# Turned maxima in the projections' bank; the scores' ring with 16 uses a unit

**Profiler page.** The page is one execution under the profiler, slowest core; times in us unless marked ns, Lnnn a source line. Parts: engine busy times, 40 slices in busy tenths (PEclk is TensorE's granted clock), DMA queues, the critical chain, the costliest instruction groups (busy, mean ns, idle before and its releaser), DMA issues.

```text
span 711.2 us, 13953 instructions
## 1 busy us (share of the span) xinstructions
PE 685.9 (96%) x4269; PEld 414.5 (58%) x4269; DVE 480.6 (68%) x902; ACT 448.5 (63%) x857; POOL 276.4 (39%) x247
## 2 busy tenths in 40 slices
PE   8899999999999999999999999999999999999997
PEld 7644354444444444445444444433388999999996
DVE  4487978888888797887888878787234355535410
ACT  3325777677768767777776877776854554455442
POOL 6582072052225207306213421300065466655653
PEclk9857999999999999999999999999999999999999
DMA  5745321222112221222212221110000000000001
GB/s 194 197 89 190 83 55 47 53 60 67 47 45 58 65 57 45 48 64 57 56 45 49 67 64 47 46 47 3 1 1 1 30 31 29 0 29 29 29 0 60
DMA packets 25144, 38.94 MB, mean 55 GB/s; under 512 B 6646, under 2 KB 10012, under 8 KB 25116
## 3 DMA queue, kind: packets, MB, share of 16 engines
q1 hardware_dynamic: 22812, 32.55, 18.0%
q10 hardware_dynamic: 2304, 6.03, 2.3%
HBM read 8.67 MB, written 4.19 MB: 18 GB/s over the span
## 4 chain that ended last, share of the span: by engine, by line
PE 80%; DVE 12%; issue 5%; ACT 1%; POOL 1%; SPq 1%; DVEq 0%; DMA 0%; POOLq 0%; ACTq 0%
PE work L974 13%; PE pv L1041 13%; PE scores L974 13%; PE shifted L1077 12%; PE scores L1059 9%; DVE neg_max L872 8%; PE shifted L1284 6%; PE pv L1284 3%; PE scores L1284 3%; PE work L1030 2%; PE scores L987 1%; PE work L992 1%; DVE stats L724 1%; DVE resid L762 1%; PE work L1013 1%
## 5 line engine op out<-in xcount | busy, mean ns | idle before, releaser
L872 DVE TENSOR_REDUCE neg_max<-scores 128x1 f32<-128x512 f32 x512 | 328.2, 682 | 84.5 <-PE scores L1059 82.3
L607 ACT ACTIVATE probs<-shifted 128x512 f32<-128x512 f32 x504 | 279.6, 599 | 77.6 <-PE shifted L1077 75.0
L1059 PE MATMUL scores<-k_stack,q_stack 48*128 48x512 f32 x512 | 201.9, 475 | 13.1 <-DVE neg_max L872 11.2
L1077 PE MATMUL shifted<-q_stack,k_stack 50*128 50x512 f32 x504 | 195.3, 459 | 0.1
L1077 PEld LDWEIGHTS shifted<-q_stack,k_stack 50*128 50x128 f32 x504 | 80.8, 186 | 126.3 <-ACT probs L607 106.1
L1041 PE MATMUL pv<-probs,v_ones 128*32 128x512 f32 x1024 | 137.3, 608 | 0.3 <-ACT probs L607 0.2
L502 POOL TENSOR_TENSOR q_stack<-probs,q_stack 128x512 fp32r<-128x512 f32 x64 | 82.8, 1298 | 102.8 <-ACT probs L701 97.7
L1059 PEld LDWEIGHTS scores<-k_stack,q_stack 48*128 48x128 f32 x512 | 82.7, 192 | 36.3 <-DVE neg_max L872 32.0
L698 ACT ACTIVATE q_stack<-scores,b_now 128x512 fp32r<-128x512 f32 x64 | 44.1, 690 | 86.8 <-PE scores L974 86.8
L367 POOL TENSOR_TENSOR rstd<-mean_var,eps 128x4 f32<-128x4 f32 x16 | 3.2, 201 | 168.6 <-DVE mean_var L730 168.6
L739 DVE TENSOR_SCALAR xhat<-resid,mean_var,rstd 128x256 f32 (+1 forms) x36 | 36.6, 1079 | 25.0 <-POOL rstd L369 25.0
(11 more groups left out here) (202 smaller groups left out, 1133.6 us busy)
## 6 DMA issues: line engine op xcount, KB each, us to landing
q_stack<-q_hi SPq DMA_DIRECT2D x128, 64.0 KB, 2.2
k_stack<-k_hi SPq DMA_DIRECT2D x124, 64.0 KB, 2.2
q_stack<-q_lo SPq DMA_DIRECT2D x64, 64.0 KB, 2.2
k_stack<-k_lo SPq DMA_DIRECT2D x64, 64.0 KB, 2.2
out_dram<-resid ACTq DMA_DIRECT2D x8, 512.0 KB, 2.6
resid<-in_x_dram SPq DMA_DIRECT2D x1, 3072.0 KB, 10.2
probs<-in_L_cond_w_dram SPq DMA_DIRECT2D x2, 1024.0 KB, 7.2
resid<-in_x_dram ACTq DMA_DIRECT2D x1, 512.0 KB, 3.6
```

The source lines that it names most:

```text
L607: act.activation(probs[:, kt % 2, h, :], bank[:, :], ACT.Exp, scale=float(HD) ** -0.5).then_inc(exp_ok, 1)
L872: dve.tensor_reduce(neg_max[:, g % 2, col:col + 1], score_bank(g, t)[:, :], AX.X, ALU.max, negate=True).then_inc(max_ok, 1)
L1059: pe.matmul(score_bank(g, t)[:, :], q_stack[rows, g, pair, P * qt:P * qt + P], k_stack[rows, g, pair, :], start=True, stop=True).then_inc( ...
L1077: pe.matmul(shifted_bank(i, slot, t)[:, :], k_stack[rows, slot, pair, P * kt:P * kt + P], q_stack[rows, slot, pair, :], start=True, stop=T ...
```

**Timings so far.**

| | before |
|---|---|
| median of 3 runs | 713.3 us (712.89 to 713.62) |
| profiled execution | 713.03 us, its span 711.2 us |
| PE (TensorE matmul) busy | 685.9 us, 96% |
| DVE (VectorE) busy | 480.6 us, 68% |
| ACT (ScalarE) busy | 448.5 us, 63% |
| POOL (GpSimd) busy | 276.4 us, 39% |
| 180 to 240 us: PE, DVE, ACT busy | 58.76, 49.82, 44.16 us of 60.00 |
| chain that ended last | PE 80%, DVE 12%, issue 5%, ACT 1% |

**Computes.**

```python
xn = _layernorm(x, ln1_w, ln1_b)
shift_a, scale_a = jnp.split(t_emb @ wt_attn + bt_attn, 2, axis=-1)
xn = _modulate(xn, shift_a, scale_a)              # xn * (1 + scale) + shift
q, k, v = (split_heads(xn @ w + b) for w, b in ((wq, bq), (wk, bk), (wv, bv)))
scores = jnp.einsum('bhqd,bhkd->bhqk', q, k) / math.sqrt(hd)
attn = jax.nn.softmax(scores, axis=-1)
out = jnp.einsum('bhqk,bhkd->bhqd', attn, v).transpose(0, 2, 1, 3).reshape(B, S, D)
x = residual + (out @ wo + bo)
xn = _modulate(_layernorm(x, ln2_w, ln2_b), shift_f, scale_f)   # from wt_ffn
x = x + (gelu(xn @ w1 + b1) @ w2 + b2)
```

**Modification.** The turned maxima go to `work` (16 partitions by 128) instead of taking one turn in the ring of the three `scores` banks. The ring then has 16 uses a unit instead of 17, with the same order as `shifted`: three banks in turn, bent at the last two tiles of a batch. `turn_max` waits for the reader of the last use of `work`, and stands behind `sum_values` of tile 2 in TensorE's order. VectorE takes the low part (`take_max`) in front of the maximum of tile 2, no longer behind it, and TensorE waits for it at t == 4, ahead of the next use of `work`.

```diff
--- before.py
+++ after.py
@@ -187,15 +187,22 @@
             if not isinstance(value, int) or value > 0:
                 eng.wait_ge(s, value)
 
-        ITEMS, MAX_ITEM = TILES + 1, 3
+        def in_turn(unit, t):
+
+            m = TILES * unit + t
+            return {TILES * UB - 2: 0, TILES * UB - 1: 2}.get(m, m % 3)
+
+        def age(unit, t):
+
+            m = TILES * unit + t
+            return next(k for k in range(1, 5)
+                        if in_turn((m - k) // TILES % UB, (m - k) % TILES) == in_turn(unit, t))
 
         def score_bank(g, t):
 
-            return scores[(ITEMS * g + t + (t >= MAX_ITEM)) % 3]
-
-        def max_bank(g):
-
-            return scores[(ITEMS * g + MAX_ITEM) % 3][0:TILES, 0:P]
+            return scores[in_turn(g, t)]
+
+        turned_max = work[0:TILES, 0:P]
 
         def shifted_ring(i):
 
@@ -205,14 +212,7 @@
 
             if not live(i, B):
                 return shifted_ring(i)[t % 4]
-            m = TILES * unit + t
-            return shifted[{TILES * UB - 2: 0, TILES * UB - 1: 2}.get(m, m % 3)]
-
-        def shifted_age(unit, t):
-
-            m = TILES * unit + t
-            return next(k for k in range(1, 5) if shifted_bank(0, (m - k) // TILES % UB, (m - k) % TILES)
-                        is shifted_bank(0, unit, t))
+            return shifted[in_turn(unit, t)]
 
         def steps(i):
 
@@ -595,7 +595,7 @@
                             if live(s - 2, UNITS):
                                 wait(act, max_in[g % 2], (16 * (s - 2 + 2 - g % 2)) if isinstance(s, int)
                                      else 64 * i + 16 * (g - g % 2))
-                            act.copy(m_hi[:, :], max_bank(g)).then_inc(m_hi_ok, 1)
+                            act.copy(m_hi[:, :], turned_max).then_inc(m_hi_ok, 1)
                         if live(s - LAG, UNITS):
                             u = s - LAG
                             wait(act, shifted_ok, TILES * u + t + 1)
@@ -761,9 +761,10 @@
                 r = resid[:, one(b), 2 * half:2 * half + 2, :].rearrange("p b t d -> p (b t) d")
                 dve.tensor_tensor(r, work[:, :].rearrange("p (t d) -> p t d", t=2), r, ALU.add).then_inc(x1_ok, 1)
 
-            def take_max(u, g):
+            def take_max(u):
+
                 wait(dve, m_hi_ok, u + 1)
-                dve.tensor_tensor(m_lo[:, :], max_bank(g), m_hi[:, :].bitcast(F32),
+                dve.tensor_tensor(m_lo[:, :], turned_max, m_hi[:, :].bitcast(F32),
                                   ALU.subtract).then_inc(m_lo_ok, 1)
 
             def take_pv(u, unit, b):
@@ -862,6 +863,8 @@
                 for g in range(steps(i)):
                     s = UB * i + g
                     for t in range(TILES):
+                        if t == 2 and live(s - 1, UNITS):
+                            take_max(s - 1)
                         if live(s, UNITS):
                             if (g, t) == (0, 7) and live(i + 1, B) and not (isinstance(i, int) and i == 0):
                                 wait(dve, bn_ok, i + 2)
@@ -878,8 +881,6 @@
                                 add_modulation_bias(1, pv, MOD)
                             if (g, t) == (0, 11):
                                 take_value_bias()
-                        if t == 2 and live(s - 1, UNITS):
-                            take_max(s - 1, g)
                         if g in (0, 2) and t in (1, 5) and live(i - 1, B):
                             take_pv(UB * (i - 1) + g + t // 4, g + t // 4, i - 1)
                         if live(i + 1, B) and not (isinstance(i, int) and i == 0):
@@ -1020,9 +1021,22 @@
                                    [parts(wqkv["o"], ALL, c, ALL) for c in range(C)])
                 last.then_inc(wo_mm, 1)
 
-            def turn_max(u, slot, g):
-                wait(pe, max_ok, TILES * (u + 1) + int(live(u + 1, UNITS)))
-                pe.transpose(max_bank(g), neg_max[:, slot, :], ident[:, :]).then_inc(max_turned, 1)
+            def turn_max(i, g, u):
+
+                if g == 0:
+                    wait(pe, attn_ok, UB * i - 3)
+                elif g == 1:
+                    wait(pe, v_next_ok, 2 * i + 1)
+                elif g == 2 and live(i - 1, B):
+                    wait(pe, attn_ok, UB * i - 1)
+                elif g == 2:
+                    wait(pe, xm_lo_ok, 2 * i + 4)
+                elif live(i - 1, B):
+                    wait(pe, at_lo_ok, 2 * i - 1)
+                else:
+                    wait(pe, qk_ok, 4 * i + 6)
+                wait(pe, max_ok, TILES * (u + 1))
+                pe.transpose(turned_max, neg_max[:, (g + 1) % 2, :], ident[:, :]).then_inc(max_turned, 1)
 
             def turn_pv(u):
                 wait(pe, pv_sb_ok, u + 1)
@@ -1046,14 +1060,7 @@
                 if t == 0:
                     wait(pe, stack_in[g % 2], 192 * (s // 2 + 1) if isinstance(s, int)
                          else 384 * i + 192 * (g // 2 + 1))
-                if t < MAX_ITEM:
-                    wait(pe, max_ok, TILES * s - ((1, 0, 0) if g == 0 else (2, 1, 0))[t])
-                elif t < MAX_ITEM + 2:
-                    wait(pe, max_ok, TILES * s + t - 1)
-                elif t == MAX_ITEM + 2:
-                    wait(pe, m_lo_ok, s)
-                else:
-                    wait(pe, max_ok, TILES * s + t - 3 + 1)
+                wait(pe, max_ok, TILES * s + t + 1 - age(g, t))
                 e, pair, qt, _ = score_tile(t)
                 rows = slice(HALF * e, HALF * e + K_A)
                 pe.matmul(score_bank(g, t)[:, :], q_stack[rows, g, pair, P * qt:P * qt + P],
@@ -1067,7 +1074,7 @@
                 if t == 3 and not live(i, B):
                     wait(pe, max_ok, TILES * UNITS)
                 if live(i, B):
-                    wait(pe, exp_ok, TILES * u + t + 1 - shifted_age(slot, t))
+                    wait(pe, exp_ok, TILES * u + t + 1 - age(slot, t))
                 elif g == 0 and t < 4:
                     wait(pe, exp_ok, TILES * u - (t == 0))
                 else:
@@ -1096,6 +1103,8 @@
                                 pe.wait_ge(v_next_ok, 2)
                                 pe.wait_ge(w_lo_ok, 2)
                                 pe.wait_ge(bias_ok, 2)
+                        if t == 4 and live(s - 1, UNITS):
+                            wait(pe, m_lo_ok, s)
                         if t % 2 == 0:
                             project(i, g, t)
                         if g in (0, 2) and t in (0, 4) and live(i - 1, B):
@@ -1120,10 +1129,10 @@
                             wait(pe, attn_ok, UB * B - 2)
                             wait(pe, ym_lo_ok, int(t == 4))
                             turn_y(0, int(t == 4), work)
-                        if t == 2 and live(s - 1, UNITS):
-                            turn_max(s - 1, (g + 1) % 2, g)
                         if t == 2 and live(s - 3, UNITS):
                             sum_values(s - 3, (g + 1) % UB, T - 1, i if g == 3 else i - 1)
+                        if t == 2 and live(s - 1, UNITS):
+                            turn_max(i, g, s - 1)
                         if t in (6, 10, 14) and live(s - LAG, UNITS):
                             sum_values(s - LAG, (g + LAG) % UB, (t - 6) // G, i if g >= LAG else i - 1)
```

**Outcome.** The edit cost 2.6% of the run time.

The changed kernel takes 731.0 us (median of 4 runs, 729.5 to 733.7) against 713.1 us before: ratio 1.0255, 95% interval 1.0223 to 1.0287, slower by 17.9 us. The profiled execution took 729.52 us, its span is 727.7 us against 711.2.

What follows compares the result with a forecast made beforehand. TensorE's program order was taken to bound the kernel (busy 58.76 of 60 us). About 2.0 us a batch, 14 us over seven batches, less 3 us of removed waits, made 11 us more: 724 us, 8 times in 10 between 711 and 733.

Steps and rivals of the forecast that it cites:

- The sum: Over the attention batches: about 2.0 us a batch, 14 us over seven, less 3 us of removed waits: 11 us more.
- TensorE's turn of pv would start 0.7 us later: In a batch's first and third unit, ScalarE's later copy of pv makes TensorE's turn of pv start 0.7 us later.
- each new stall is paid in full: Where the change acts, TensorE is busy 58.76 of 60 us, so any new stall of it costs its full length.
- VectorE would wait about 0.8 us for the rounding: At tile 2, VectorE waits about 0.8 us for ScalarE's rounding, with the score ready, as the low part stands in front.
- the other two units lose 0.3 us each: Transpose behind 1.06 us of value sums, low part needed before the projection at tile 4: estimated 0.3 us each.
- 3 us of waits are removed: Of the scores' waits for maxima, at most about 9 us removable, 3 us go that no new stall covers.
- The other side: At the turn of pv, scores 3 and 4 fill the stall, removed waits are kept: 707 us; faster by over 0.2%: 0.17.

**Why the prediction came out as it did.**

The forecast was 724 us with a range of 711 to 733; measured were 731.0, slower by 17.9 us where 11 were forecast. The direction and the place were right. The sum was too small, one of its terms was left at nothing, and several misses inside it cancelled.

The main cause of the 17.9 us: the turned maxima come later, and in their program order two engines stand behind them with work that TensorE needs soon. ScalarE copies pv behind the rounding of the maxima, VectorE reduces tile 2 behind their low part. With the copy in front of the rounding and the low part behind the maximum of tile 2, and with bank, place of the turn and ring as changed, the kernel took 717.5 us: 13.5 of the 17.9 us came back. In a batch in which the clock of TensorE did not fall, 0.91 of 1.42 us came back (59.97, 59.06 and 58.55 us a batch). The 13.5 us hold more than that: of the 12.6 us between the two profiled executions, 5.3 are this gain in six batches, 1.1 the last batch of attention, 1.5 lie before the fourth turn of the maxima (mean clock 0.80 against 0.82), and 4.8 in two places where the changed kernel's clock was lower (2.7 in one batch, 2.1 behind the last turn of the maxima). Either order alone gave less: the copy first 3.7 us, the low part behind the maximum 7.2.

- **That TensorE's turn of pv would start 0.7 us later, twice a batch, and that each new stall is paid in full.** The stall was as forecast: 0.70 and 0.71 us in the timelines, 16 waits of 11.7 us in all. That it is paid in full was wrong: with the copy moved in front alone, the kernel won 3.7 us, and nothing in a batch with full clock (59.96 against 59.97 us). There it gave 0.29 us in the first and third units, where two stalls of 0.7 went, and cost 0.30 in the second, where the low part now came too late for the projection. With VectorE's low part behind its maximum as well, the copy's place gave 0.68 in the first and third units, so VectorE's delay had hidden a part of it.
- **That VectorE would wait about 0.8 us for the rounding with the score of tile 2 ready.** It did, 23.9 us in 32 waits. The forecast named this wait and gave it no price of its own. This is the step that failed: taking the low part behind the maximum again brought the wait to 3.8 us and the time down by 7.2 (0.53 a batch with full clock). VectorE was busy 49.8 of 60 us before; in the first unit the late maximum of tile 2 delayed that of tile 3, whose bank the score of tile 6 needs.
- **That the other two units lose 0.3 us each.** In the fourth, the turn of the maxima waited 2.5 us in 7 times (0.36) for the low part of the attention. The second had no wait at its turn and lost nothing of its own: from its turn to the third unit's it took 0.28 us more than before (13.50 against 13.22), and the wait at the third unit's turn is 0.29. Missing in the forecast was a wait at the turn itself in the first and third units, 5.1 us in 15 times: the division that frees the bank ends just behind the value sums. These waits are still there with both orders moved, and that kernel still takes 4.6 us more than the one before (717.5 - 712.9). How much of the 4.6 each of them makes was not isolated.
- **That 3 us of waits are removed.** The scores' waits for maxima fell from 11.2 to 7.1 us. But with the low part behind the maximum the kernel took 722.3 us with 17 uses of the ring a unit and 723.8 with 16, and a batch with full clock 59.53 and 59.44. The removed waits were no gain that can be measured. The ring of 16 pays only where the maximum of tile 2 is late: with the low part in front, going back to 17 cost 20.3 us. The forecast also put tile 5 among those that meet a bank used two tiles before; these are tiles 3 and 4 only, and tile 5 took the bank of the turned maxima.
- **The other side, in which scores 3 and 4 run early, fill the stall and bring 707 us.** TensorE did run both early and still waited 0.7 us.
- **The sum: 2.0 us a batch, 14 in seven batches, less 3.** That is 1.6 us a batch net. A batch with full clock grew by 1.42 (59.97 against 58.55), and from the fourth turn of the maxima to the last, seven batches, the time grew by 13.4 us, 10.7 without the 2.7 of the batch in which the clock fell. That this is near the forecast 11 is luck: the copy's stalls were priced too high, and against that the 3 us of removed waits were not gained, and VectorE's wait and the wait at the turn had no price. What the forecast had at nothing besides lies outside these batches, in the clock and at the ends: 2.7 us in one batch (62.68 us) in which the clock fell; 2.0 from the span's start to the fourth turn (85.36 against 83.39); 1.1 behind the last turn (223.22 against 222.08), where the clock was 0.91 in the first 20 us against 1.00 before. With nothing but the turn put behind the value sums the start took 85.18 us, at the same mean clock of 0.80, so most of its 2.0 us come with that place. These parts make the 16.5 us between the profiled executions; the profiled one of the changed kernel was the fastest of four.

Program order is what ties these waits together: in one unit the value sums ended at 234.67 us, and from then on the copy of pv was free to go, but ScalarE stood idle in front of the rounding until 235.35, 1.20 us in all. The Trainium skill ("TensorE: Matmul & The Clock Gate", section "Architectural detail: the array is 16× 32×32, not 1× 128×128") says that the queues of ScalarE and VectorE are strictly first in, first out. The trace agrees: moving the copy in the program, and nothing else, took its 11.7 us of waits to 0.8.

Step by step from the kernel before, by medians: the turn of the maxima behind the sums alone, 3.35 us (716.1); with the bank and its waits as well, 6.1 more (722.3); with the ring of 16, 1.5 more (723.8, the intervals just touch); with the low part in front, 7.2 more (731.0). In a batch with full clock the same steps are 0.22, 0.76, -0.09 and 0.53 us. So the 1.5 us of the ring of 16 are no finding.

**What to carry to other kernels.**

Before a result is moved to a buffer that has other readers, look at every engine's program order behind the instruction that reads it: an engine that stands in line with free work behind a late operand passes the delay on. Price each such line by itself, and expect that delays of equal length that run at the same time hide one another, and that a new order has a price elsewhere: a stall that is taken away alone may give back nothing. Compare a stretch in which the clock is the same, as a median can hold more than the change. A ring with fewer uses shows its worth only against the order that it is run with: the same step from 17 to 16 uses was worth 20 us in one order and nothing that can be measured in the other.

**What the runs showed of the hardware.**

The changed kernel ran at a lower mean clock of TensorE than the one before, and its clock fell after some of its stalls and not after others of the same shape. The windows of the kernel after, for three pieces of one batch and the same three of the next (stretch, length, busy time and count of PE, PEld, DVE, ACT and POOL, then the granted clock, DMA share and GB/s):

```profile
203.00:207.00 4.00, 2.98 (x21) 1.08 (x20) 2.68 (x7) 2.38 (x6) 0.00 (x0) 1.00 0.45 109
207.00:211.00 4.00, 3.86 (x23) 1.98 (x24) 3.96 (x10) 3.14 (x7) 0.00 (x0) 1.00 0.37 88
211.00:215.00 4.00, 4.00 (x24) 1.93 (x23) 3.74 (x11) 2.52 (x5) 2.50 (x4) 1.00 0.01 2
263.00:267.00 4.00, 2.98 (x21) 1.08 (x20) 2.68 (x7) 2.38 (x6) 0.00 (x0) 1.00 0.45 109
267.00:271.00 4.00, 4.00 (x20) 1.44 (x20) 3.96 (x10) 2.05 (x6) 0.00 (x0) 0.67 0.36 87
271.00:275.00 4.00, 4.00 (x22) 1.97 (x22) 2.97 (x9) 2.75 (x5) 2.14 (x3) 0.90 0.01 2
```

The stretches from 203 and from 263 us are the same to the last digit, TensorE busy 2.98 of 4 us in both, with new waits of TensorE in them (0.30 us for the division and 0.71 for the copy of pv). After the first the clock stayed at 1.00 (2.4 GHz); after the second it was 0.67 in the mean, part of it at the lower level of 1.2 GHz, and eight value sums took 1.90 us instead of 1.06. It fell again at 297 us (0.76), and this batch took 62.68 us instead of 59.97. So the same rows can be followed by a full or by a lower clock. Over the four runs of the changed kernel the mean clock was 0.969, 0.968, 0.964 and 0.963 at 730.4, 729.5, 731.7 and 733.7 us, where the kernel before had 0.976 to 0.978 and stayed within 1.1 us. That the stalls bring the falls is likely but not shown: with the low part behind the maximum alone TensorE has the same 11.7 us of waits for the copy, and its profiled execution lost no clock within a batch (mean 0.976).

The Trainium skill ("TensorE: Matmul & The Clock Gate", section "Terms") puts the penalty of a throttled stretch at about its length times the missing share of the clock. By that rule, an estimate: 0.032 x 727.7 - 0.024 x 711.2 = 6.2 us between the two profiled executions. The trace shows less: TensorE's busy time grew by 3.4 us, the one disturbed batch lost 2.7 (by the rule 0.05 x 62.68 = 3.1, an estimate too), and 1.1 were lost behind the last turn of the maxima. No run here took the clock's part away alone, so how much of the 17.9 us it is stays open.
